# A two-layer transformer block kernel: the first experts' loop written out, masks two batches ahead, weight split moved

### What does this kernel compute?

```python
# L0 experts: x is (8, 256, 128), 16 experts of width 32
route = masked / denom * capacity
_, seq_ids = jax.lax.top_k(jnp.transpose(route, (2, 0, 1)), S // 2)
h = gelu(einsum('ebld,edf->eblf', x[b_idx, seq_ids], w1) + b1)
out = einsum('eblf,efd->ebld', h, w2) + b2
z = x + zeros_like(x).at[b_idx, seq_ids].add(out)
ffn = (z - mean(z)) / sqrt(var(z) + 1e-5) * gamma + beta
x = x + gb * ffn                      # gb folded into gamma and beta
# L1 attention of a batch
h = layernorm(x) * (1 + ca) + sa      # q, k, v from h
attn = softmax(clip(q @ k.T * scale) * decay); x = x + ga * (attn @ v @ Wo)
# L1 experts: gelu(x @ [sw1, rw1]) ..., weights used as a high and a low part
```

### Which lines change?

The loop over the first experts is written out for all batches, with constant addresses. Masks and masked values of batches 0 and 1 are made ahead, those of batch b + 2 inside batch b, and DVE makes the masked values between the statistics and the normalising. PE reads `h2t` directly, so ACT's copy `h2c` goes. PE waits for `zn` of the batch two back, no longer of the one before. The 16 steps of layer 1's batch -1 go to batches 3 to 7. ACT's high part of the weights and a small exponential, which loads its table, come before the loop; the low part goes from DVE to POOL, in nine pieces, before the loop. `TOPK_WARM` is 76 in place of 56. The diff, cut to its core:

```diff
-TOPK_WARM = 56
+TOPK_WARM = 76
...
+        ahead = {3: range(0, 2), 4: range(2, 4), 5: range(4, 6), 6: range(6, 9), 7: range(9, H)}
...
 # gpsimd
-                gp.wait_ge(s_zn, b + 3)
+                gp.wait_ge(s_zn, b + 1)
...
-            over_pairs(gp, experts0, body1)
+            def w1_low():
+                gp.wait_ge(f_w1h, 1)
+                for f in range(0, NF1, 2):
+                    cols = slice(f * 128, f * 128 + 256)
+                    ins = gp.tensor_tensor(w1s[:, 1, cols], wl("w1b")[:, cols], w1s[:, 0, cols].bitcast(F32), ALU.subtract)
+                ins.then_inc(f_w1l, 1)
+            w1_low()
+            for b in range(B):
+                body1(-1, ahead.get(b, ()))
+                experts0(b)
 # scalar
-            def experts0(b, i, last=False):
-                if not last:
-                    act.wait_ge(s_zn, b + 2)
-                    copy_h2(b + 1, 1 - i)
+            w1_high()
+            table_for(ACT.Exp)
...
-            def w1_high():
-                act.wait_ge(s_zx, B)
-                nc.scalar.activation(w1s[:, 0, :], wl("w1b"), ACT.Copy).then_inc(f_w1h, 1)
-            run_loop(act, body1, past=2, first=w1_high, started=True, last=before_last1)
+            run_loop(act, body1, past=2, started=True, last=before_last1)
 # vector
-                if not last:
-                    mask_hidden(b + 1, 1 - i)
                 dve.wait_ge(s_z, b + 1)
...
                 ins.then_inc(s_zmv, 1)
+                if b + 2 < B:
+                    mask_hidden(b + 2)
                 dve.wait_ge(s_zrs, b + 1)
+                ge(dve, s_zg, b - 1)
...
-            mask_hidden(0, 0)
+            mask_hidden(0)
+            mask_hidden(1)
...
-            run_loop(dve, body1, past=2, aside=w1_low, started=True, last=before_last1)
+            run_loop(dve, body1, past=2, started=True, last=before_last1)
 # tensor
-            def experts0(b, i, last=False):
-                if not last:
-                    mask(b + 1, 1 - i)
+            def experts0(b):
+                i = b % 2
                 pe.wait_ge(s_hm, b + 1)
-                pe.wait_ge(s_h2c, b + 1)
-                pe.wait_ge(s_zn, b + 1)
+                ge(pe, s_zn, b - 1)
...
-                    ins = mm(o, h2c[:, i, t * 128:(t + 1) * 128], ident, start=False, stop=True)
+                    ins = mm(o, h2t[:, T * b + t * 128:T * b + (t + 1) * 128], ident, start=False, stop=True)
                 ins.then_inc(s_z, 1)
+                if b + 2 < B:
+                    mask(b + 2)
...
+                if b == 0 and r == 0:
+                    pe.wait_ge(s_zn, B)
...
-            mask(0, 0)
-            over_pairs(pe, experts0, body1)
-            pe.wait_ge(s_zn, B + 2)
+            mask(0)
+            mask(1)
+            for b in range(B):
+                body1(-1, ahead.get(b, ()))
+                experts0(b)
```

More of the change, by code:

```diff
@@ L226, in build @@
         hm = sb("hm", [128, 2, NF0, T])
-        h2c = sb("h2c", [128, 2, T])
         zn = sb("zn", [128, 2, NT, C])
@@ L246, in build @@
         s_zst, s_zmv, s_zeps, s_zrs, s_zn = (sem(f"z_{n}") for n in ("stats", "meanvar", "eps", "rstd", "normal"))
-        s_h2c = sem("h2_copied")
         s_zg, s_zb, s_zx = sem("z_gamma"), sem("z_beta"), sem("z_added")
@@ L792, in _, with w1_high, table_for @@
             spreading()
-            def copy_h2(b, i):
-                nc.scalar.activation(h2c[:, i, :], h2t[:, ds(T * b, T)], ACT.Copy).then_inc(s_h2c, 1)
-            def experts0(b, i, last=False):
-                if not last:
-                    act.wait_ge(s_zn, b + 2)
-                    copy_h2(b + 1, 1 - i)
+            def w1_high():
+                nc.scalar.activation(w1s[:, 0, :], wl("w1b"), ACT.Copy).then_inc(f_w1h, 1)
+            w1_high()
+            def table_for(function):
+                nc.scalar.activation(spare[0:1, 254:255], half[0:1, 0:1], function)
+            table_for(ACT.Exp)
             def body1(b, ticks=range(H)):
@@ L882, in before_last1 @@
                     gelu1(0, f)
-            act.wait_ge(s_h2, B)
-            copy_h2(0, 0)
-            over_pairs(act, experts0, body1)
-            def w1_high():
-                act.wait_ge(s_zx, B)
-                nc.scalar.activation(w1s[:, 0, :], wl("w1b"), ACT.Copy).then_inc(f_w1h, 1)
-            run_loop(act, body1, past=2, first=w1_high, started=True, last=before_last1)
+            for b in range(B):
+                body1(-1, ahead.get(b, ()))
+            run_loop(act, body1, past=2, started=True, last=before_last1)
             act.wait_ge(f_r, 2)
@@ L1072, in _, with mask_hidden @@
             step(nc.vector.tensor_scalar(sel[:, :], route[:, :], -1.0, None, ALU.is_equal))
-            def mask_hidden(b, i):
+            def mask_hidden(b):
+                i = b % 2
                 dve.wait_ge(s_mask, b + 1)
@@ L1100, in _ @@
             dve.wait_ge(s_ge, 16)
-            nc.vector.memset(spare[:, 0:1], 0.0).then_inc(s_zn, 2)
-            mask_hidden(0, 0)
+            mask_hidden(0)
+            mask_hidden(1)
             def ln_stats1(i, b):
@@ L1169, in body1 @@
                         normalise1(1, b - 2, xn4)
-            over_pairs(dve, experts0, body1)
+            for b in range(B):
+                body1(-1, ahead.get(b, ()))
+                experts0(b)
             def low1(q):
@@ L1468, in _, with mask, experts0 @@
             pe.wait_ge(s_ot, 4 * B)
-            def mask(b, i):
+            def mask(b):
+                i = b % 2
                 for f in range(NF0):
                     ins = mm([ps_a, ps_b][i][f // 2][:, f % 2 * T:(f % 2 + 1) * T],
-                             spread[:, ds((E0 * b + 4 * f) * F0, 128)], selb[:, :], start=True, stop=True)
+                             spread[:, (E0 * b + 4 * f) * F0:(E0 * b + 4 * f) * F0 + 128], selb[:, :], start=True, stop=True)
                 ins.then_inc(s_mask, 1)
-            def experts0(b, i, last=False):
-                if not last:
-                    mask(b + 1, 1 - i)
+            def experts0(b):
+                i = b % 2
                 pe.wait_ge(s_hm, b + 1)
-                pe.wait_ge(s_h2c, b + 1)
-                pe.wait_ge(s_zn, b + 1)
+                ge(pe, s_zn, b - 1)
                 for t in range(NT):
                     o = ps_pv[i][:, t * C:(t + 1) * C]
+                    tok = slice(t * 128, (t + 1) * 128)
                     for f in range(NF0):
-                        mm(o, hm[:, i, f, t * 128:(t + 1) * 128], wl("w2", f * C, C), start=(f == 0), stop=False)
-                    mm(o, sel[:, t * 128:(t + 1) * 128], b2m[:, ds(b), :].rearrange("p a c -> p (a c)"),
-                       start=False, stop=False)
-                    ins = mm(o, h2c[:, i, t * 128:(t + 1) * 128], ident, start=False, stop=True)
+                        mm(o, hm[:, i, f, tok], wl("w2", f * C, C), start=(f == 0), stop=False)
+                    mm(o, sel[:, tok], b2m[:, b, :], start=False, stop=False)
+                    ins = mm(o, h2t[:, T * b + t * 128:T * b + (t + 1) * 128], ident, start=False, stop=True)
                 ins.then_inc(s_z, 1)
+                if b + 2 < B:
+                    mask(b + 2)
             def scores1(b, h):
```

### Where does the old version spend its time?

How to read it: one execution, slowest core, us unless ns; L and a number is a source line. 1 busy time by engine, 2 the same in 40 slices (tenths; PEclk the granted TensorE clock), 3 DMA queues, 4 the chain that set the end, 5 groups by cost and what they waited for, 6 DMA issues and landing times.

```text
span 728.8 us, 14939 instructions
## 1 busy us (share of the span) xinstructions
PE 632.7 (87%) x5086; PEld 406.0 (56%) x5091; DVE 499.9 (69%) x1159; ACT 465.0 (64%) x980; POOL 348.3 (48%) x578
## 2 busy tenths in 40 slices
PE   4789889888988899666789999899898799999996
PEld 2444444444444354565556565565565566988885
DVE  3778988888888137564797888988988211754456
ACT  2168888888888655010888889889899667043320
POOL 4254676676664440175767777777778100000000
PEclk9669999999999979897689999999999889999999
DMA  8323332331331000002021021021020000000000
GB/s 322 94 49 83 104 88 54 94 94 48 94 101 41 2 1 0 1 2 54 12 51 47 14 60 44 16 59 45 16 59 1 1 0 1 9 8 16 8 9 14
DMA packets 20302, 33.08 MB, mean 45 GB/s; under 512 B 4778, under 2 KB 12371, under 8 KB 20100
## 3 DMA queue, kind: packets, MB, share of 16 engines
q1 hardware_dynamic: 20196, 32.12, 16.1%
q0 software_dynamic: 32, 0.02, 0.0%
HBM read 8.95 MB, written 1.07 MB: 14 GB/s over the span
## 4 chain that ended last, share of the span: by engine, by line
PE 52%; DVE 19%; ACT 15%; issue 9%; POOL 4%; DMA 0%; DVEq 0%; POOLq 0%; ACTq 0%; SPq 0%
PE bank L1638 9%; PE bank L1583 7%; DVE negmax L966 7%; PE bank L1304 5%; PE bank L1325 5%; PE bank L1510 4%; ACT prob L812 4%; PE bank L1351 3%; PE bank L1521 3%; PE bank L1500 2%; PE bank L1421 2%; ACT hid L869 2%; PE bank L1340 2%; DVE negmax L1136 2%; DVE clip L1129 2%
## 5 line engine op out<-in xcount | busy, mean ns | idle before, releaser
L966 DVE TENSOR_REDUCE negmax<-bank 128x2 f32<-128x512 f32 x256 | 164.4, 686 | 29.3 <-PE bank L1304 28.1
L647 POOL TENSOR_TENSOR dec<-clip,w_late 128x512 f32<-128x512 f32 x128 | 139.4, 1096 | 48.7 <-DVE clip L1129 40.1
L689 ACT ACTIVATE probs<-bank 128x512 f32<-128x512 f32 x256 | 138.7, 594 | 35.2 <-PE bank L1311 34.4
L812 ACT ACTIVATE prob<-dec,negmax 128x256 f32<-128x256 f32 x256 | 116.7, 511 | 16.5 <-DVE negmax L1136 15.4
L1129 DVE TENSOR_SCALAR clip<-bank 128x512 f32<-128x512 f32 x128 | 87.1, 680 | 30.8 <-PE bank L1500 28.8
L1510 PE MATMUL bank<-w_early,prob 128*128 128x128 f32 x512 | 86.9, 294 | 14.7 <-ACT prob L812 14.5
L869 ACT ACTIVATE hid<-bank,w_late 128x512 f32<-128x512 f32 x72 | 49.5, 688 | 67.3 <-PE bank L1583 66.2
L1325 PE MATMUL bank<-probs,v 128*32 128x256 f32 x1024 | 82.5, 394 | 7.0 <-ACT ot L695 6.8
L1136 DVE TENSOR_REDUCE negmax<-dec 128x2 f32<-128x512 f32 x128 | 86.3, 674 | 0.0
L1304 PE MATMUL bank<-stack 32*128 32x256 f32 x512 | 67.9, 341 | 17.0 <-DVE negmax L966 15.9
L1304 PEld LDWEIGHTS bank<-stack 32*128 32x128 f32 x512 | 41.6, 194 | 73.3 <-DVE negmax L966 58.1
(11 more groups left out here) (224 smaller groups left out, 917.3 us busy)
## 6 DMA issues: line engine op xcount, KB each, us to landing
stack<-hl SPq DMA_DIRECT2D x96, 128.0 KB
stack<-hl SPq DMA_DIRECT2D x128, 64.0 KB, 2.1
w_late<-in_late SPq DMA_DIRECT2D x1, 3379.0 KB, 16.1
tabs<-table_rows SPq DMA_DIRECT2D x8, 256.0 KB, 3.1
tabs<-table_rows SPq DMA_DIRECT2D x8, 128.0 KB, 3.5
out<-x_all SPq DMA_DIRECT2D x8, 128.0 KB, 1.9
w_early<-in_early SPq DMA_DIRECT2D x1, 960.0 KB, 5.2
x_all<-in_x SPq DMA_DIRECT2D x1, 896.0 KB, 7.0
```

The costliest lines, as they stand in the source:

```text
L647: gp.tensor_tensor(dec[:, u % 4, :], clip[:, u % 2, :], wl("decay"), ALU.mult).then_inc(c_mul, 1)
L689: nc.scalar.activation(probs[:, r % 2, j, :], ps_t[n % 3][:, :], ACT.Exp, scale=SCALE0).then_inc(s_exp, 1)
L812: ins = nc.scalar.activation(prob1[:, h % 2, t * T:(t + 1) * T], dec[:, h % 4, t * T:(t + 1) * T], ACT.Exp, bias=negmax1[:, h % 4, t:t + 1])
L966: nc.vector.tensor_reduce(negmax[:, g, w, :, j], ps_s[n % 3][:, :].rearrange("p (t k) -> p t k", t=NT), AX.X, ALU.max, negate=True).then_i ...
```

### What were the times without the change?

| what | value |
|---|---|
| median of 3 runs | 733.86 us (732.1 to 736.26) |
| profiled execution, own time | 730.64 us |
| its span | 728.8 us |
| PE, DVE, ACT, POOL busy | 87%, 69%, 64%, 48% of the span |
| 305 to 314 us: PE, DVE, ACT, POOL busy | 7.57, 5.31, 0.83, 5.89 us; granted clock 1.00 |
| 325 to 345 us: the same | 11.58, 9.31, 2.44, 10.10 us; granted clock 0.81 |
| 345 to 350 us: the same | 2.34, 3.96, 3.55, 4.84 us; granted clock 0.50 |
| top-k on DVE | 280.63 to 296.99 us |
| ACT's table load before the first exponential of layer 1 | 348.56 us, 1.28 us |
| first product of layer 1's decay on POOL | 346.35 us |

### What was expected?

It took POOL to set the pace where the change acts, at 4.12 us a batch. Gains of 7.2 + 2.4 + 1.3 + 2.5 = 13.4 us took 733.9 to 720.5 us, 8 chances in 10 between 715.5 and 725.5.

### Did it help?

Change in run time: -1.1%.

The changed kernel took 724.41 us (median of 7 runs, 719.33 to 732.23) beside 731.79 us before in the same rounds: ratio 0.9888, 95% interval 0.9846 to 0.9930, so about 8 us or 1.1% faster. Timed once more in later rounds, beside other kernels, it took 725.03 us against 732.39 us, ratio 0.9912 (0.9880 to 0.9944). The comparisons leave disturbed runs out; the medians and spans in brackets do not.

What follows compares the result with a forecast made beforehand.

Steps and rivals of the forecast that it cites:

- four gains: Terms of the forecast: 7.2 us expert stage, 2.4 us idle matmuls, 1.3 us ACT's weight split and table load, 2.5 us DVE's split.
- The stage paced by POOL: First experts' loop: POOL needs 4.12 us a batch, so eight batches plus one deviation take 33.9 us, not 41.1; 7.2 us gained.
- Masks two ahead fill only idle time of DVE: First experts' loop: DVE needs about 2.9 us a batch, below POOL's 4.12, also with masks two batches ahead.
- 20 more idle matmuls in the top-k: End of top-k: 76 idle matmuls, not 56, keep the first expert batch off half clock; first sum ready 2.4 us sooner.
- ACT's high part of the weights and its table load ahead: Moved under the top-k: 2.12 and 1.28 us, of which some 1.3 us had held the first exponential.
- DVE's half of the split: Weight split, 3.08 us on DVE where it is never idle, moves to idle POOL; counted as 2.5 us gained.
- The clock as it was: PE's clock: the sum counts a clock gain only for the first expert batch, no loss from half clock later.
- the way to the other side: POOL's split slows DVE's top-k and PE stays at half clock through more of layer 1: 5 us lost, 739 us; slower 0.02.

### Why was the prediction right in direction and 4 us too hopeful?

It forecast 720.5 us (715.5 to 725.5) as a sum of four gains of 13.4 us; measured were 724.4 and 725.0 us, 7 to 8 us gained. The gain is thus some 6 us short of the sum. That the time is only 4 us off is in part luck: the sum was taken from 733.9 us, and the kernel before came out at 731.8 us over seven executions. The main cause of the gain is the stage of the first experts, 7.1 us shorter, mostly because the last batch no longer waits behind the early steps of layer 1, together with DVE's half of the weight split, 3.0 us off the path. In the profile at the median time, part of this was lost beside longer stretches of PE at half clock, which the sum had left as they were.

- **The stage paced by POOL, 41.1 to 33.9 us: held.** It took 33.95 us, at 4.1 us a batch, in place of 41.09. Of this 5.4 us is the last batch (9.5 us after the one before it, now 4.1). With layer 1's 16 early steps put back in their old batches the gap was 8.4 us and the stage 38.1: PE stood 4.0 us before v's projection, for DVE's low parts of q and k. So the place of the early steps is worth 4.2 us of the 5.4. The rest of the stage, 1.8 us, lies in the batches before the last; the rolled loop took 4.46 to 4.48 us for each of the first three, and the written-out one 4.1 for the first two, with masks one ahead as well as two.
- **Masks two ahead fill only idle time of DVE: held for DVE and POOL.** With masks one ahead the stage was 0.66 us longer.
- **20 more idle matmuls in the top-k, 2.4 us: held as a step, when the clock held.** From the selection to the first deviation it is 6.79 us and was 8.90, so 2.1 us; with 56 of them it was 9.13, and in two of seven profiles with 76 it was 8.4. The 56 had ended 5.2 us before the end of the top-k in the kernel before (296.99 - 291.83), not 5.4 as the prediction has it, which changes nothing in its sum. In the time of the whole kernel 76 or 56 made no difference (ratios 0.9888 and 0.9912 against 0.9867, intervals overlapping).
- **ACT's high part of the weights and its table load ahead, 1.3 us: missed.** The first exponential came 1.0 us sooner after POOL's first product (2.5 us in place of 3.5), but the second came 5.44 us after it in both kernels, since it waits for DVE. Worth nothing. With the 2.12 us of the high part back in their old place, and the table load still early, the first exponential came at 2.5 us all the same.
- **DVE's half of the split, 2.5 us: held, a little more.** POOL's decay product of head 16, the first of batch 1, follows that of head 15 after 1.19 us and not 4.18, so 3.0 us; with the split back it was 4.18 again and the kernel took 726.6 us.
- **The clock as it was: the step that failed.** The steps add up to 7.1 + 2.1 + 0 + 3.0 = 12.2 us. The prediction had PE at half clock for longer as the way to the other side and gave it only a small chance, as all or nothing; it came in part. Two profiles of the changed kernel differ by 0.937 to 0.951 in mean clock and 722.6 to 715.1 us in span; (0.951 - 0.937) x 2 x 720 = 20 us at half clock go with 7.6 us, by the trace 20.4 us and so 0.37 us each; a straight line through the 15 compared executions of the changed kernel gives 0.23. In the longer one 2.7 us went in layer 1's first batch (20.6 us at half clock, not 13.7), 1.5 us near 405 us and 2.5 us near 430 us, and 4.7 us had gone in layer 0, which the change does not touch. In the shorter one nothing went there: its steps add up to 7.3 + 0.5 + 3.0 = 10.8 us, and from the end of the top-k to its end it was 10.9 us shorter than the kernel before. So the steps reach the end of the kernel where the clock lets them.

How long PE is at half clock goes with the order that the change chose. With masks one ahead and all else the same the kernel took 717.3 and 719.2 us (ratios 0.9813 and 0.9819), 5.8 us less than the changed kernel beside it, at a mean clock of 0.952 against 0.940: 0.012 x 2 x 720 = 17 us at half clock, an estimate of 4.0 to 6.4 us at 0.23 to 0.37 us each. That masks two ahead cost some 6 us is shown by both comparisons, and that the clock goes with it by the 25 executions; that the clock is the cause is argued from that estimate, and through which of PE's waits is open. One candidate is the wait before batch 4, 2.52 us and not 1.17, since PE has run ahead of DVE; but in four of the six profiles with that wait PE stayed at full clock just behind it. Nor do the profiles place the cost: behind the top-k the two orders differ by 5.4 us in one pair of profiles and by 0.5 us in the other. With the early steps in their old batches, which makes the stage 4.2 us longer, the kernel took 721.2 us at a clock of 0.948, no more than the changed kernel. Its profile gained 8.7 us behind the top-k with 36 us at half clock there, the changed kernel's shorter one 10.9 us with 40 us: the longer stage shows where the clock is about equal. 29 idle matmuls between the last expert batch and head 4 held the clock over that entry, changed nothing in the pace of the first nine heads there, and were followed by 29 us at half clock with PE always busy in the records.

The Trainium skill, "TensorE: Matmul & The Clock Gate", part on the HAM clock gate, says that the default state is throttled and activity releases the throttle. The rows agree on the two levels, 1.2 and 2.4 GHz. They do not show the release in the run with 29 idle matmuls, where PE was recorded busy for 29.00 of 29.00 us at 0.50; there the measurement decides.

### What carries over to other kernels?

Find the engine that paces a stage by the distance between the same instruction of two batches (4.1 us here); reordering the others gains only where one of them makes the pacing engine late, which here was 5.4 us for one batch, 4.2 of them by the place of the early steps, while masks two ahead brought 0.7 us over all eight. Letting PE run further ahead than its consumers need is not free: one batch ahead beat two by 6 us although the stage itself grew by 0.7 us. PE's waits grew with two ahead, 2.5 us and not 1.2 at one place; that they are the reason was not shown. Where executions of one program differ by 20 us at half clock, compare kernels by several executions and their mean clock, and take the steps from landmarks of the trace.

### What did the runs show of the hardware?

- PE at half clock while its records fill the time: 29 us in one run, 7.5 us in the changed kernel near 430 us. An estimate of what half clock cost in this kernel is 0.23 to 0.37 us per us, from 15 executions and from two profiles.
- The same program has different stretches at half clock in different executions, also in layer 0: the top-k ended at 293.5 and at 298.2 us in two profiles of the changed kernel.
- POOL's split of the weights, nine subtractions in 6.20 us, ran beside DVE's top-k and did not lengthen it (15.74 against 15.73 us). But DVE's normalisation out of `x_all` took 0.60 us at 8.78 us, with POOL idle, 1.00 us for batch 0 of layer 1 beside POOL's product `zg`, and 1.81 us for batch 1 beside two decay products:

```profile
8.78 0.60 DVE L983 TENSOR_SCALAR xn<-x_all,meanvar,rstd 128x128 f32<-128x128 f32 x2 [1.19 <-POOL rstd L490]
...
319.96 1.00 DVE L1121 TENSOR_SCALAR xn<-x_all,meanvar,rstd 128x128 f32<-128x128 f32 x2
...
341.38 1.81 DVE L1121 TENSOR_SCALAR xn<-x_all,meanvar,rstd 128x128 f32<-128x128 f32 x2
```

  The Trainium skill, "SBUF — State Buffer", part "Who interferes with whom", says that `tensor_scalar` can take the port pair that DVE shares with GpSimd and that the later one is then blocked. The rows of the kernel after agree: `zg` ended at 320.89 us and the normalisation beside it at 320.96, the decay products at 343.11 and the normalisation at 343.19, and it is 0.60 us where POOL does nothing.
- A table load taken out of the way of the first exponential saved 1.0 us for this instruction and nothing behind it.
